# Layer 1's GpSimd work moved to VectorE, and the expert blocks of layer 2 ordered in turns of five

**Profile.** How to read it: one execution, slowest core, us unless ns; L and a number is a source line. 1 busy time by engine, 2 the same in 40 slices (tenths; PEclk the granted TensorE clock), 3 DMA queues, 4 the chain that set the end, 5 groups by cost and what they waited for, 6 DMA issues and landing times. The chain is left out here.

```text
span 1899.9 us, 21358 instructions
## 1 busy us (share of the span) xinstructions
PE 1553.6 (82%) x6839; PEld 1065.0 (56%) x6872; DVE 1225.2 (64%) x1884; ACT 991.8 (52%) x1311; POOL 460.9 (24%) x331
## 2 busy tenths in 40 slices
PE   5665778899958988986277866748999999999997
PEld 2222334444435655656256644427888888888886
DVE  7897788899979999976656667755532222222222
ACT  5764788899947877855146564644421212211210
POOL 0000111121114334325712112236023213212311
PEclk9998988999979999995589988879999999999999
DMA  7764533212123333317845537657000000001002
GB/s 279 260 221 160 205 100 100 83 57 73 39 68 100 108 98 107 108 43 271 299 160 178 163 125 245 205 181 269 1 34 34 0 34 34 34 1 34 0 1 89
DMA packets 117904, 218.54 MB, mean 115 GB/s; under 512 B 12708, under 2 KB 39588, under 8 KB 115364
## 3 DMA queue, kind: packets, MB, share of 16 engines
q1 hardware_dynamic: 112100, 199.34, 31.0%
q0 software_dynamic: 5120, 16.78, 2.5%
q10 hardware_dynamic: 576, 1.05, 0.2%
HBM read 149.10 MB, written 68.03 MB: 114 GB/s over the span
## 5 line engine op out<-in xcount | busy, mean ns | idle before, releaser
L2345 ACT ACTIVATE ffn_h<-ffn_pg,ffn_gate_chunk 128x512 f32<-128x512 f32 x64 | 44.0, 687 | 324.4 <-PE ffn_pg L2422 275.5
L2508 DVE SCALAR_TENSOR_TENSOR ffn_h<-ffn_pu,ffn_up_scale,ffn_h 128x512 f32<-128x512 f32 x64 | 48.1, 751 | 231.5 <-PE ffn_pu L2422 231.5
L2518 DVE SCALAR_TENSOR_TENSOR x<-ffn_po,ffn_out_scale,x 128x512 f32<-128x512 f32 x128 | 87.3, 745 | 148.9 <-PE ffn_po L2441 148.9
L2396 POOL TENSOR_TENSOR ffn_hl<-ffn_h,ffn_hh 128x512 fp32r<-128x512 f32 x64 | 82.4, 1288 | 413.2 <-ACT ffn_hh L2352 413.2
L940 POOL TENSOR_TENSOR l_rr<-l_rr,constants 128x1 f32<-128x1 f32 x32 | 28.8, 901 | 485.7 <-DVE l_rr L967 485.7
L2441 PE MATMUL ffn_po<-ffn_hh,ffn_wh 128*128 128x512 f32 x256 | 101.1, 395 | 3.5 <-DVE x L2518 2.9
L2422 PE MATMUL ffn_pg<-zhi,ffn_wh 128*128 128x512 f32 x256 | 101.6, 397 | 0.0
L2422 PE MATMUL ffn_pg<-zhi,ffn_wl 128*128 128x512 f32 x256 | 101.2, 395 | 0.0
L2422 PE MATMUL ffn_pu<-zhi,ffn_wh 128*128 128x512 f32 x256 | 101.1, 395 | 0.0
L2422 PE MATMUL ffn_pu<-zhi,ffn_wl 128*128 128x512 f32 x256 | 101.1, 395 | 0.0
L2422 PE MATMUL ffn_pu<-zlo,ffn_wh 128*128 128x512 f32 x256 | 101.1, 395 | 0.0
(11 more groups left out here) (361 smaller groups left out, 4484.2 us busy)
## 6 DMA issues: line engine op xcount, KB each, us to landing
wkv_k<-in_fside SPq DMA_DIRECT2D x64, 256.0 KB, 2.9
ratio<-wkv_fn SPq DMA_DIRECT2D x64, 256.0 KB, 2.3
wkv_ek<-exp_k SPq DMA_DIRECT2D x48, 256.0 KB, 3.0
wkv_ekv<-exp_k_times_v SPq DMA_DIRECT2D x48, 256.0 KB, 4.0
moe_zt<-tokens_by_slot SPq DMA_DIRECT2D x39, 256.0 KB, 2.8
expert_out<-moe_zt SPq DMA_DIRECT2D x39, 256.0 KB, 2.0
moe_wl<-in_moe_up SPq DMA_DIRECT2D x16, 512.0 KB, 7.2
ffn_raw<-in_gated SPq DMA_DIRECT2D x8, 1024.0 KB
```

Of the source, the lines that this page charges most:

```text
L2345: eng.activation(hf[t][:, :], p_g[t][:, :], ACT.Silu, scale=scale).then_inc(*E(f"silu{t}").inc)
L2396: eng.tensor_tensor(hl[t][slot % 2][:, :], hf[t][:, :], hh[t][slot % 2][:, :].bitcast(F32), ALU.subtract).then_inc(*E(f"hl{t}").inc)
L2508: eng.scalar_tensor_tensor(hf[t][:, :], p_u[t][:, :], scale, hf[t][:, :], ALU.mult, ALU.mult).then_inc(*E(f"h{t}").inc)
L2518: last = eng.scalar_tensor_tensor(x[:, o, :], p_o[:, o, :], out_s[:, o:o + 1], x[:, o, :], ALU.mult, ALU.add)
```

**Starting point.**

| what | value |
|---|---|
| median of three runs | 1903.88 us (1903.72 to 1904.03) |
| profiled execution: its own time | 1901.7 us |
| profiled execution: span in the profile | 1899.9 us |
| busy over the span: PE, DVE, ACT, POOL | 82%, 64%, 52%, 24% |
| layer 1: first and last start of z (POOL, line 1356), 16 tiles | 558.3 us, 810.1 us |
| layer 1: copy of x (DVE, line 1394), mean of one | 498 ns |
| layer 1: splitting off z's low part (DVE, line 1400), mean of one | 1452 ns |
| layer 2: same split of a block (DVE, line 2180), mean of one | 679 ns |
| stage A: first and last start of a product (PE, line 1897, wh by zhi), 39 blocks | 959.7 us, 1126.1 us |
| stage A: idle of PE ahead of those products | 29.1 us |
| stage B: first and last start of a product (PE, line 1927, wh by hhi), 39 blocks | 1142.6 us, 1261.8 us |
| stage B: idle of PE ahead of those products | 39.1 us |
| table loads on ACT in stages A and B (lines 340, 483, 1998) | 16, 16 and 15, of 1283 ns |

**Task.**

```python
# recurrence (every layer); r = x, k = v = fside
a_t = a_(t-1) * decay + exp(k_t) * v_t        # forwards and backwards in time
b_t = b_(t-1) * decay + exp(k_t)
num = nf + nb - ekv + exp(u + k) * v
den = df + db - ek  + exp(u + k)
z   = sigmoid(r) * num / max(den, 1e-8) * (0.8 + 0.2 * tf)

# feed-forward of layer 1
h   = act_quant(fwht(z))  @ ternary(w_up).T
h   = square(relu(h))
out = act_quant(fwht(h))  @ ternary(w_down).T

# feed-forward of layer 2: 8 experts, the best 2 of each token
eo  = (silu(z @ w_gate_proj[e]) * (z @ w_up_proj[e])) @ w_down_proj[e]
out = sum of the two eo, weighted, + z
```

**Patch.** In layer 1 all of GpSimd's work goes to VectorE. The copy of x is dropped, ScalarE reads x itself; the conversion of the second quantised tile goes from VectorE to ScalarE; one small operation of the first scale is dropped. The order on TensorE, ScalarE and VectorE is new.

In layer 2 both stages run in turns of five blocks, with one recurrence unit for each turn, and every engine has a written order within a turn. PSUM has a third bank for transposed blocks, for gate and up, and for the output of the down product; the split tiles stay pairs. Units 0 to 7 run in stage A in one set of buffers, units 8 to 15 in stage B in two sets, which lie in the part of the expert weights that is free by then. The bound on k + u goes from VectorE to GpSimd. In stage B the table preloads of the recurrence are dropped. The last piece of the down weights is loaded after the last block's hidden tile is stored.

```diff
 # layer1, ScalarE
-                eng.wait_ge(*E("x_copy").at(i))
-                eng.activation(gate[p][:, :], gate[p][:, :], ACT.Sigmoid).then_inc(*E("gate").inc)
+                eng.activation(t3(gate[p][:, :]), x_tile(i), ACT.Sigmoid).then_inc(*E("gate").inc)
+            def q2_cols(i, p):
...
+                eng.activation(qt2[p][:, :], p_u[:, :], ACT.Identity, bias=c["neg_of_half"][:, :]).then_inc(*E("qt2").inc)
 # layer1: gated and sums_and_differences now stand under block.vector
-        @block.gpsimd
+        @block.vector
...
-                for i in due(j, 2, TILES):
-                    sums_and_differences(i, i % 2)
-                for i in due(j, 1, TILES):
-                    w.products(eng, i, i % w.slots)
-                for i in due(j, 0, TILES):
-                    gated(i, i % 2)
 # layer1, order on VectorE (each for its own tile of the pipeline)
+   scan_d(1) sums_and_differences(2) max1(1) scales1(1) low_h(2) scan_n(1) products(1) gated(0)
+   residual(4) newton(2) max2(2) cap(0) scales2(2) dt.low(0) quotient(2) low_z(0)
 # experts
-        p_zt, p_gu, p_ht, p_eo = banks[0:2], banks[2:4], banks[4:6], banks[0:2]
+        p_zt, p_gu, p_ht, p_eo = [banks[k] for k in (0, 1, 7)], [banks[k] for k in (2, 3, 6)], banks[4:6], banks[0:3]
-            w = Wkv(core, r, c, d, ratio3, 3, 1, preloads=("exps", "recip"))
+            w = Wkv(core, r, c, d, ratio3, 3, 1, preloads=("recip",), count=A_TURNS)
+            v = Wkv(core, r, c, d, ratio3, 3, 2, first=A_TURNS, count=UNITS - A_TURNS, tiles=lent)
+    A_TURN, B_TURN = 5, 5
 # experts, TensorE, stage A (block q of turn j - lag)
-            for j in range(NB + 1):
-                if j < NB:
-                    cols_of_z(j)
-                if j >= 1:
-                    gate_up(j - 1)
+            for j in range(A_TURNS + 1):
+   cols_of_z(1) gate_up(0) cols_of_z(2) cols_of_z(3) gate_up(1) cols_of_z(4) gate_up(2) gate_up(3)
+   cols_of_z(0 of the next turn) gate_up(4)
 # experts, VectorE, stage A
+   z_low(1) z_low(2) newton quotient hidden(0) scan_d z_low(3) hidden(1) scan_d backward, both
+   z_low(4) hidden(2) hidden(3) scan_n z_low(0 of the next turn) den, scan_n backward, hidden(4)
 # experts, VectorE, stage B
+   h_low(1) scan_d h_low(2) scan_d backward h_low(3) both den h_low(4) scan_n newton
+   h_low(0 of the next turn) scan_n backward, quotient
 # experts, GpSimd, each turn
+   bound products num_u num_later
 # experts, SP, end of each turn of stage A
+                if 1 <= j <= DOWN_PIECES:
+                    load_down(j - 1)
```

More of the change, by code:

```diff
@@ L291, with __init__ @@
 class Wkv:
[L295 removed]
+    def __init__(self, core, scope, c, d, out, layer, slots, gate=None, preloads=(), banks=(),
+                 first=0, count=UNITS, tiles=None):
         self.preloads, self.layer, self.c, self.banks = preloads, layer, c, banks
[L297 to L298 removed]
+        self.core, self.slots, self.gate, self.count = core, slots, gate, count
+        of_units = lambda t: t[:, first * TIME:(first + count) * TIME]
+        self.d, self.out = {k: of_units(d[k]) for k in ("fside", "ek", "ekv")}, of_units(out)
+        of_layer = lambda t: t[:, layer * UNITS + first:layer * UNITS + first + count]
+        self.tag = f"wkv{layer}_{first}_"
         self.u, self.decay, self.neg_gain = of_layer(c["u64f"]), of_layer(c["decayf"]), of_layer(c["neg_gainf"])
[L300 to L303, removed]
+        self.k_in = core.dma_event(self.tag + "loaded", slots)
+        self.ek_in = core.dma_event(self.tag + "ek_loaded", slots) if layer else None
+        self.ek_sent = core.dma_event(self.tag + "ek_stored", slots) if not layer else None
+        self.sent = core.dma_event(self.tag + "stored", slots)
         self.e = {}
[L305 removed]
+        buf = lambda n: tiles(n) if tiles else [core.sb(scope, f"wkv{layer}_{n}{p}", [P, TIME], F32) for p in range(slots)]
         self.k, self.ek, self.eu, self.ekv = buf("k"), buf("ek"), buf("eu"), buf("ekv")
@@ L309, in E @@
     def E(self, name):
-        return self.e.setdefault(name, self.core.event(f"wkv{self.layer}_{name}"))
+        return self.e.setdefault(name, self.core.event(self.tag + name))
     def load(self, eng, i, p):
@@ L453, in num_on_tensor, with set_ends, bound, both @@
         last.then_inc(*self.E("num").inc)
-    def den(self, eng, i, p):
+    def set_ends(self, eng):
+        for p in range(self.slots):
+            eng.memset(self.bd[p][:, TIME - 1:TIME], 0.0)
+            eng.memset(self.bn[p][:, TIME - 1:TIME], 0.0).then_inc(*self.E("ends").inc)
+    def bound(self, eng, i, p):
+        eng.wait_ge(*self.k_in[p].at(i // self.slots))
+        if i >= self.slots:
+            eng.wait_ge(*self.E("den").at(i - self.slots))
+            eng.wait_ge(*self.E("newton").at(i - self.slots))
+        eng.tensor_scalar(self.eu[p][:, :], self.k[p][:, :], self.u[:, ds(i, 1)], 30.0, ALU.add, ALU.min).then_inc(*self.E("capped").inc)
+    def both(self, eng, i, p):
         fd = self.fd[p][:, :]
@@ L1235, in _ @@
                 for i in due(j, 1, TILES):
+                    dt.product(eng, i, i % 2)
+                for i in due(j, 1, TILES):
                     hadamard_z(i, i % 2)
@@ L1240, in _ @@
                     w.den_on_tensor(eng, i, i % w.slots)
+                for i in due(j, 4, TILES):
+                    cols_of_y(i, i % 2)
                 for i in due(j, 2, TILES):
@@ L1321, in _ @@
                     split_h(i, i % 2)
+                for i in due(j, 4, TILES):
+                    y_out(i, i % 2)
+                for i in due(j, 2, TILES):
+                    w.recip_exp(eng, i, i % w.slots)
                 for i in due(j, 0, TILES):
@@ L1325, in _ @@
                     round1(i, i % 2)
+                for i in due(j, 0, TILES):
+                    dt.high(eng, i, i % 2)
+                for i in due(j, 3, TILES):
+                    q2_cols(i, i % 2)
+                for i in due(j, 1, TILES):
+                    q1_cols(i, i % 2)
                 for i in due(j, 1, TILES):
                     w.take_den(eng, i, i % w.slots)
[L1328 to L1333, removed]
                 for i in due(j, 0, TILES):
@@ L1336, in _ @@
                 for i in due(j, 1, TILES):
-                    w.recip_exp(eng, i, i % w.slots)
+                    w.ln(eng, i, i % w.slots)
+                for i in due(j, 1, TILES):
+                    dt.evacuate(eng, i, i % 2)
                 for i in due(j, 1, TILES):
@@ L1811, in _ @@
                 pad(eng, k)
+            eng.wait_ge(*table_in.at(0))
+            first_rows = [row_of(n) for n in range(2)]
             first_set_over(eng)
-            eng.wait_ge(*table_in.at(0))
-            for j in range(2):
-                load_block(j)
-            for j in range(NB + 1):
[L1817 to L1820, removed]
-                if j >= 1:
-                    store_hidden(j - 1)
-                wkv(j)
@@ L1824, in _ @@
[L1824 to L1834, removed]
+            for j in range(A_TURNS + 2):
+                for n in block_a(j, 1, 2):
+                    load_block(n)
+                for n in block_a(j, 1, 3):
+                    load_block(n)
+                for u in unit_a(j, 1):
+                    w.load_ek(eng, u, u % w.slots)
+                for n in block_a(j, 1, 4):
+                    load_block(n)
+                for n in block_a(j, 0, 0):
+                    load_block(n)
+                for n in block_a(j, 2, 4):
+                    store_hidden(n)
+                for u in unit_a(j, 1):
+                    w.load_k(eng, u, u % w.slots)
+                for u in unit_a(j, 2):
+                    w.store(eng, u, u % w.slots)
+                for n in block_a(j, 1, 0):
+                    store_hidden(n)
+                for n in block_a(j, 0, 1):
+                    load_block(n)
+                for n in block_a(j, 1, 1):
+                    store_hidden(n)
+                for n in block_a(j, 1, 2):
+                    store_hidden(n)
+                for n in block_a(j, 1, 3):
+                    store_hidden(n)
+                if 1 <= j <= DOWN_PIECES:
+                    load_down(j - 1)
@@ new lines, in _ @@
+            eng.wait_ge(*E("gate_up").at(NB - 1))
+            for j in range(B_TURNS + 3):
+                for n in block_b(j, 1, 2):
+                    load_hidden(n)
+                for n in block_b(j, 1, 3):
+                    load_hidden(n)
+                for n in block_b(j, 1, 4):
+                    load_hidden(n)
+                for u in unit_b(j, 3):
+                    v.store(eng, u, u % v.slots)
+                for n in block_b(j, 0, 0):
+                    load_hidden(n)
+                for u in unit_b(j, 0):
+                    v.load_ek(eng, u, u % v.slots)
+                for n in block_b(j, 0, 1):
+                    load_hidden(n)
+                for n in block_b(j, 2, 4):
+                    store_out(n)
+                for u in unit_b(j, 0):
```

(237 more changed lines are left out.)

187 lines of the change are left out of this document (71 added, 116 removed).

**Forecast.** VectorE was taken to bound layer 1 and lead stage B, with no engine full in stage A. Savings of 22 + 22 + 16 - 3 = 57 us gave 1847 us, range 1812 to 1883.

**Outcome.** Run time went down by 3.6%.

The changed kernel takes 1836.45 us (median of four runs, 1831.05 to 1838.01) against 1903.8 us before: a ratio of 0.9642, 95% interval 0.9622 to 0.9663, or 67 us less. The profiled execution, the fastest of the four, has a span of 1829.2 us against 1899.9 us, 70.7 us less, and the two traces divide this as follows (starts of instructions, in us; the last column is after minus before).

What follows compares the result with a forecast made beforehand.

Steps and rivals of the forecast that it cites:

- Layer 1, 22 us forecast from 15.4 us a tile: Layer 1: without GpSimd, VectorE gives back 3.4 and 1.8 us, gains 2.7; tiles fall from 16.8 to 15.4 us.
- the rival that they are slow without GpSimd's doing: Layer 1 scans: VectorE gains 0.9 us a tile, layer 2's orders give nothing, near 1920 us; chance of slower 0.11.
- The next limit, forecast as ScalarE and VectorE together: Layer 1: ScalarE gains the 1.2 us conversion on 39.65 of 50 us, coming close to VectorE at 14.5 us.
- Stage A, 22 us forecast: Layer 2, stage A: third bank and splits ahead of the recurrence take most of 29 us TensorE idle, saving 22 us.
- Stage B, 16 us forecast: Layer 2, stage B: VectorE leads, TensorE idles 39 us; shorter turns raise DMA share from 0.60 to over 0.7, saving 16 us.
- 3 us forecast for the late down piece: Between stages A and B: the last down piece, loaded after the last hidden tile, costs about 3 us.

**Why the prediction was right in its sum and wrong in a reason.**

The kernel was forecast at 1847 us, 57 us less than before, and took 1836.45 us, 67 us less. The main cause is the new fixed order of the instructions, in layer 2 together with what came with it: TensorE no longer waits for work that is held up by the recurrence on another engine. With the new order of layer 2 and two banks instead of three, stage A took 138.9 us from first to last product, against 166.4 us before and 136.8 us in the changed kernel; three banks in the old order left it at 166.9 us. In layer 1, moving work from VectorE to ScalarE in the old order left the kernel at 1904.99 us and a tile at 16.6 us. With the same work moved and GpSimd's work still on GpSimd, the new order took a tile to 15.5 us; TensorE's wait for the recurrence's backward scan fell from 15.6 us of 180 us to 0.6 us of 170 us. Taking GpSimd's work away as well gave the kernel 3 us more, with overlapping intervals.

- **Layer 1, 22 us forecast from 15.4 us a tile.** The pace came out, 15.5 us a tile and 19.6 us saved over 15 steps, but by luck: the step put the engines' work at about 14.5 us a tile and went up to 15.4 us without naming what holds the tile there. TensorE does, and its 44.96 of 50 us at 16.8 us a tile, 15.1 us, was not counted. The faster end of the layer gave 8 us more, and layer 1 changed alone took 27 us off the kernel. The reason failed. The step read: without GpSimd the scans and z's split give back 3.4 us a tile, for 2.7 us of work that comes. They do become fast (2309 to 1217 ns), so the rival that they are slow without GpSimd's doing is out. But with GpSimd's work put back and the order kept the scans stay near 1.2 us, VectorE loses some 0.6 us a tile, and the tiles again take 15.5 us. The 3.4 us were a price of the old order, in which VectorE's long instructions started while GpSimd was at work.
- **The next limit, forecast as ScalarE and VectorE together.** It is TensorE: busy 49.84 of 50 us, and with four matmuls of each tile left out the tile fell to 14.9 us and the kernel by 12 us. VectorE was then busy 49.37 of 50 us, which is 14.7 us a tile, so that its forecast of about 14.5 us was not far off; it only stood behind TensorE's 15.5.
- **Stage A, 22 us forecast, 29.6 us measured.** The wait named, that of TensorE for the split, was the right one: its idle time fell from 29.7 to 6.9 us, 23 us. The 6 us on top are busy time of the same matmuls, with the granted clock up from 0.96 to 0.98; I had counted idle time alone. The third bank, named beside the order, brought about 2 us of the stage.
- **Stage B, 16 us forecast, 18.9 us measured.** The DMA share rose from 0.66 to 0.74, as forecast, and 13.3 us of the 21.3 us that TensorE still idles are waits for the hidden rows from the DMA. The 16 us were counted on idle time, of which 39 us were seen; 6.8 us of these lie ahead of the stage's first product, and within the stage idle time fell by 11.4 us. The other 7.6 us are busy time that was not counted, so the size is right partly by luck. That VectorE leads held before (88.85 against TensorE's 86.33 of 119 us); afterwards the two are level (77.08 and 78.70 of 100 us).
- **Between the stages, 3 us forecast for the late down piece, 5.4 us measured.** From the last product of stage A, ScalarE begins with the down weights 1.2 us later than before (at 1072.64 after 1065.7 us, against 1131.80 after 1126.1 us), and then does its part of a recurrence unit between the second and the third piece, about 3.3 us. So the late piece accounts for some 1.2 us, and most of the rest is that unit, which the forecast did not count. The timeline of the changed kernel:

```profile
1072.64 2.00 ACT L2073 ACTIVATE moe_wh<-x 128x1024 fp32r<-128x1024 f32 x2 [5.22 <-DMA x<-in_moe_down]
...
1074.55 0.70 ACT L498 ACTIVATE wkv_fd<-wkv_fd,constants 128x512 f32<-128x512 f32 x1
1075.27 1.28 ACT L503 ACT_TABLE_LOAD   x1
...
1077.86 5.79 ACT L2073 ACTIVATE moe_wh<-x 128x1024 fp32r<-128x1024 f32 x6
```

The same step of the kernel before has all eight pieces in one go:

```profile
1131.80 7.68 ACT L1972 ACTIVATE moe_wh<-x 128x1024 fp32r<-128x1024 f32 x8
```

Two things stay open. In layer 1 no run has the new order with the old division of work between VectorE and ScalarE, so whether the order alone would reach TensorE's limit is not known; nor is it separated whether TensorE's wait went because the scans no longer collide with GpSimd or because TensorE comes to them later. In layer 2 the order was not separated from what came with it, the bound on GpSimd and, in stage B, the second set of buffers and the dropped table loads. Two numbers speak against the bound's move as the whole cause. In stage A 9.7 us of TensorE's 29.7 us of idle time come from low parts that stood behind the recurrence's scan and additions on VectorE, not from the bound. And in stage B ScalarE waits as long for the bound from GpSimd, 14.5 us, as it did for the bound from VectorE, 12.4 us, while TensorE's wait for the high part fell from 20.7 to 1.4 us.

**What to carry to other kernels.**

When several in-order engines share two streams of work, look first at what stands directly ahead of the main path's instruction on each engine: here the gain came only where that placement changed, while a third bank alone and moved work alone were worth nothing. A slow instruction beside another engine's work says that the two collided in this order, not that the other engine has to lose its work. Before forecasting a gain on the busiest engine, add up the next engine's busy time per tile, since it caps the gain (TensorE had 44.96 of 50 us).

**What the runs showed of the hardware.**

Where the following operations of VectorE and GpSimd overlap, the one that starts second waits for the first, and the wait lies inside its duration, not in its idle time. From the timeline of the kernel before:

```profile
713.77 1.27 POOL L1363 TENSOR_TENSOR l_sums<-l_h 128x512 f32<-128x512 f32 x1 [8.41 <-ACT l_h L1288]
...
714.01 1.57 DVE L1400 TENSOR_TENSOR l_zl<-l_z,l_zh 128x512 fp32r<-128x512 f32 x1
...
714.99 1.75 POOL L1364 TENSOR_TENSOR l_sums<-l_h 128x512 f32<-128x512 f32 x1
...
715.50 2.32 DVE L364 TENSOR_TENSOR_SCAN wkv_fd<-decay,wkv_ek 128x512 f32<-128x512 f32 x1
```

GpSimd's second operation ends at 716.74 us. The scan that started at 715.50 ends at 717.82 us, 1.08 us after it, a little less than the 1.2 us that a scan takes alone. With GpSimd's work put back into the changed kernel the scan started first, and GpSimd paid:

```profile
668.87 1.20 DVE L370 TENSOR_TENSOR_SCAN wkv_bd<-wkv_ek,decay 128x511 f32<-128x511 f32 x1
...
669.09 2.08 POOL L1392 TENSOR_TENSOR l_sums<-l_h 128x512 f32<-128x512 f32 x1 [6.92 <-ACT l_h L1308]
...
671.12 1.29 POOL L1393 TENSOR_TENSOR l_sums<-l_h 128x512 f32<-128x512 f32 x1
```

The Trainium skill, SBUF — State Buffer, section "SBUF: two separate sides", describes an exclusive lock between a VectorE operation with two SBUF inputs and a GpSimd operation that reads SBUF, held for the whole instruction by whichever starts first. The traces agree: 2.32 us for the scan behind GpSimd, 1.20 us for a scan ahead of it, and 2.08 us for GpSimd's operation behind that scan, where its next one takes 1.29 us.

TensorE's busy share alone could not show what it had to spare: it read 49.84 of 50 us both with and without four matmuls of a tile, while the tile went from 15.5 to 14.9 us.
